# Loading the stacks of the first and the last item of a two-layer transformer in two halves of the heads

## The edit

For item 0 of layer 0 and item 31 of layer 1 (the first and the last of the 64), the six loads of 192 KB become six of 96 KB for heads 0 to 7 and then six of 96 KB for heads 8 to 15, which count on a semaphore of their own. For the last item the lower six wait only until the second scoring of the item four before has passed half of its chunks, the upper six until all of them. The first scoring waits for the upper half ahead of the first chunk that reads head 8. Whoever waits for the loads of these two items (the next item's load, the store four items later) waits for both semaphores.

```diff
+        self.in_halves = NB - 1 if index else 0
...
+            def load_heads(it, lo, hi, loaded):
+                for third in range(NPART):
+                    rows = slice(third * NPART * HD, (third + 1) * NPART * HD)
+                    cols = slice(lo * T, hi * T)
+                    sp.dma_start(qstack[rows, it.n, cols], stack_rows(it.n, 0, lo, hi)).then_inc(loaded, 16)
+                    sp.dma_start(kstack[rows, it.n, cols], stack_rows(it.n, NPART + third, lo, hi))\
+                        .then_inc(loaded, 16)
+
+            def wait_for_stacks(it):
+                sp.wait_ge(it.layer.sig.stacks_loaded, it.count(16 * NLOADS))
+                sp.sem_inc(apart, 1)
+                if it.b == it.layer.in_halves:
+                    sp.wait_ge(it.layer.sig.upper_loaded, 16 * NLOADS)
+                    sp.sem_inc(apart, 1)
...
+                halves = it.b == it.layer.in_halves
                 old = it.before(4)
-                if old:
+                if old and halves:
+                    sp.wait_ge(old.layer.sig.b_scored, old.count(old.layer.NBC, old.layer.NBC // 2))
+                    sp.sem_inc(apart, 1)
+                elif old:
                     sp.wait_ge(old.layer.sig.b_scored, old.count(old.layer.NBC))
...
-                    sp.wait_ge(last.layer.sig.stacks_loaded, last.count(16 * NLOADS))
-                    sp.sem_inc(apart, 1)
-                for third in range(NPART):
...
+                    wait_for_stacks(last)
+                load_heads(it, 0, H // 2 if halves else H, sig.stacks_loaded)
+                if halves:
+                    if old:
+                        sp.wait_ge(old.layer.sig.b_scored, old.count(old.layer.NBC))
+                        sp.sem_inc(apart, 1)
+                    load_heads(it, H // 2, H, sig.upper_loaded)
...
                 qt, heads, keys = layer.a_chunks[c]
+                if it.b == layer.in_halves and qt == 0 and heads[0] == H // 2:
+                    pe.wait_ge(sig.upper_loaded, 16 * NLOADS)
```

More of the change, by code:

```diff
@@ L102, in __init__ @@
             sem("part_rounded"), sem("part_taken"), sem("parts_ready"))
-        self.parts_stored, self.stacks_loaded = sem("parts_stored"), sem("stacks_loaded")
+        self.parts_stored, self.stacks_loaded, self.upper_loaded = (
+            sem("parts_stored"), sem("stacks_loaded"), sem("upper_loaded"))
         self.v_in_psum, self.v_ready = sem("v_in_psum"), sem("v_ready")
@@ L331, in _, with stack_rows @@
         def _(sp):
-            def stack_rows(n, first):
+            def stack_rows(n, first, lo=0, hi=H):
                 ap = scratch[n, first, :, :]
-                return bass.AP(ap.tensor, ap.offset, [[H * T, NPART * HD], [1, H * T]])
+                return bass.AP(ap.tensor, ap.offset + lo * T, [[H * T, NPART * HD], [1, (hi - lo) * T]])
+            def load_heads(it, lo, hi, loaded):
[11 more added lines that the diff above has]
+                    sp.sem_inc(apart, 1)
             def load_stacks(it):
                 sig = it.layer.sig
+                halves = it.b == it.layer.in_halves
                 old = it.before(4)
-                if old:
+                if old and halves:
+                    sp.wait_ge(old.layer.sig.b_scored, old.count(old.layer.NBC, old.layer.NBC // 2))
+                    sp.sem_inc(apart, 1)
+                elif old:
                     sp.wait_ge(old.layer.sig.b_scored, old.count(old.layer.NBC))
@@ L393, in store_parts @@
                 if old:
-                    sp.wait_ge(old.layer.sig.stacks_loaded, old.count(16 * NLOADS))
-                    sp.sem_inc(apart, 1)
+                    wait_for_stacks(old)
                 for slot, first, count in ((0, 0, 2 * NPART), (2 * NPART, NPART, NPART - 1)):
```

## The computation

```
x = x + attn0(layernorm(x))      # qkv = x @ w_in.T + b; softmax(q k^T / sqrt(8)) v; w_out
x = x + ffn0(layernorm(x))       # base linear + the low-rank adapter of the expert whose
                                 # autoencoder rebuilds this sequence best (argmin over 8)
x = x + attn1(layernorm(x))      # rotary embedding, causal softmax, W_proj
x = x + ffn1(layernorm(x))       # sigmoid(xr @ W_r.T) * (relu(xk @ W_k.T)^2 @ W_v.T), token shift
```

## Where the time went without the edit

| what | value |
|---|---|
| time, median of three runs | 1186.44 us (1185.82 to 1188.58) |
| the profiled execution's own time | 1181.86 us |
| its span | 1180.2 us |
| TensorE matmul busy | 1130.0 us, 96% of the span |
| VectorE busy | 952.5 us, 81% |
| ScalarE busy | 815.2 us, 69% |
| GpSimd busy | 588.1 us, 50% |
| mean granted clock | 0.994 of full speed |
| DMA, mean rate | 107 GB/s |

### Its profile

One profiled execution on the slowest core, in us unless ns is written; L12 is line 12 of the kernel. 1 busy time (PEld: TensorE's weight loads), 2 busy tenths in 40 slices (PEclk: granted clock), 3 DMA queues, 4 the chain that ended last, 5 costly groups with the idle time before them and its releaser, 6 DMA issues. The chain is left out here.

```text
span 1180.2 us, 37303 instructions
## 1 busy us (share of the span) xinstructions
PE 1130.0 (96%) x13132; PEld 809.1 (69%) x13132; DVE 952.5 (81%) x2399; ACT 815.2 (69%) x1793; POOL 588.1 (50%) x1131
## 2 busy tenths in 40 slices
PE   3999999999999999999999998999999999999995
PEld 2466677677777777777666676777777777777664
DVE  4878888888888888888886777889889998888753
ACT  2278767777777777767766666777777777777672
POOL 4433233232333323233232666777777777777662
PEclk9999999999999999999999999999999999999998
DMA  5865443434434343443424234445454555454400
GB/s 148 215 154 143 101 109 87 114 84 104 101 86 117 89 103 94 94 108 83 115 69 115 71 97 94 111 116 122 119 122 117 128 128 124 112 126 118 98 17 18
DMA packets 113707, 126.06 MB, mean 107 GB/s; under 512 B 15697, under 2 KB 103922, under 8 KB 104306
## 3 DMA queue, kind: packets, MB, share of 16 engines
q1 hardware_dynamic: 113090, 123.41, 43.2%
q10 hardware_dynamic: 432, 0.27, 0.1%
HBM read 84.32 MB, written 37.75 MB: 103 GB/s over the span
## 5 line engine op out<-in xcount | busy, mean ns | idle before, releaser
L593 ACT ACTIVATE probs<-b 128x512 f32<-128x512 f32 x896 | 530.0, 597 | 279.3 <-PE b L1097 275.1
L783 DVE TENSOR_REDUCE negmax<-a 128x2 f32<-128x512 f32 (+1 forms) x896 | 600.8, 682 | 126.4 <-PE a L1074 118.3
L1074 PE MATMUL a<-kstack,qstack 72*128 72x256 bf16 (+1 forms) x2048 | 353.5, 265 | 12.9 <-DMA kstack<-parts_scratch 9.3
L1097 PE MATMUL b<-qstack,kstack 75*128 75x256 bf16 (+1 forms) x2048 | 344.4, 259 | 2.2 <-ACT probs L593 1.8
L1074 PEld LDWEIGHTS a<-kstack,qstack 72*128 72x128 bf16 x2048 | 174.2, 99 | 123.2 <-DVE negmax L783 49.2
L1120 PE MATMUL o<-probs,vpad 128*32 128x256 f32 (+1 forms) x4096 | 246.7, 358 | 2.1 <-POOL probs L461 2.1
L461 POOL TENSOR_SCALAR_AFFINE_SELECT probs<-probs 128x256 f32<-128x256 f32 (+1 forms) x384 | 184.4, 489 | 80.9 <-ACT probs L593 77.8
L1097 PEld LDWEIGHTS b<-qstack,kstack 75*128 75x128 bf16 x2048 | 182.2, 97 | 27.4 <-ACT probs L593 5.3
L472 POOL TENSOR_TENSOR resid<-qk,parts 128x512 f32<-128x512 f32 x64 | 76.1, 1189 | 187.8 <-ACT parts L642 187.7
L1120 PEld LDWEIGHTS o<-probs,vpad 128*32 128x32 f32 x4096 | 109.3, 109 | 81.0 <-issue 16.2
L1071 PE MATMUL a<-mask,ident_bf 128*128 128x256 bf16 (+1 forms) x384 | 119.4, 311 | 2.2 <-DMA kstack<-parts_scratch 2.2
(11 more groups left out here) (137 smaller groups left out, 1684.5 us busy)
## 6 DMA issues: line engine op xcount, KB each, us to landing
qstack<-parts_scratch SPq DMA_DIRECT2D x192, 192.0 KB
kstack<-parts_scratch SPq DMA_DIRECT2D x192, 192.0 KB
parts_scratch<-parts SPq DMA_DIRECT2D x64, 384.0 KB, 2.6
parts_scratch<-parts SPq DMA_DIRECT2D x64, 128.0 KB, 2.5
out_dram<-x_sb SPq DMA_DIRECT2D x32, 128.0 KB, 7.0
x_sb<-in_x_dram SPq DMA_DIRECT2D x7, 512.0 KB, 4.2
qstack<-maxT SPq DMA_DIRECT2D x64, 24.0 KB
w_late<-in_w_late_dram SPq DMA_DIRECT2D x2, 672.5 KB, 5.7
```

The source lines that it names most:

```text
L593: nc.scalar.activation(probs[:, layer.probs_at(it.n, c), :], bank_b[c % 2][:, :], ACT.Exp)\
L783: nc.vector.tensor_reduce(out=negmax[:, it.n % 2, qt, heads[0]:heads[-1] + 1], in_=bank_a[c % 2][:, :].rearrange("p (h k) -> p h k", k=key ...
L1074: mm = nc.tensor.matmul(ps[:, i * keys:(i + 1) * keys], qstack[0:KROWS, it.n, h * T + qt * P:h * T + qt * P + P], kstack[0:KROWS, it.n, h ...
L1097: mm = nc.tensor.matmul(bank_b[c % 2][:, i * nq:(i + 1) * nq], kstack[0:KROWS + MROWS, it.n, h * T + kt * P:h * T + kt * P + P], qstack[0: ...
```

## A guess before measuring

The prediction took TensorE, VectorE and ScalarE to bound the kernel between its ends, with load waits of 9.35 and 2.18 us there: 1186.4 - 2.5 (start) - 1.2 (end) = 1182.7 us, 8 times in 10 between 1179.5 and 1185.8 us.

## On the chip

Run time stayed within half a per cent, down by 0.32%.

| | before | after |
|---|---|---|
| median of 22 runs each, us | 1185.80 (1181.12 to 1189.70) | 1181.59 (1178.78 to 1186.27) |
| ratio, 95% interval | | 0.9968 (0.9956 to 0.9980) |
| the profiled execution's own time, us | 1181.86 | 1180.05 |
| its span, us | 1180.2 | 1178.3 |
| TensorE matmul busy, us | 1130.0 | 1132.3 |

The change makes the kernel faster by 3.8 us by the ratio (0.0032 x 1186), by 4.2 us in the medians. Single executions of either kernel differ by 7 to 9 us, so one pair of traces can show a mechanism but not its mean worth.

What follows compares the result with a forecast made beforehand.

Steps and rivals of the forecast that it cites:

- Half of the bytes are there at 24 us, 3.5 us earlier: At the start: with some 2 us of latency, half of item 0's bytes land after about 5.5 us, 3.5 us earlier.
- Item 1's load then becomes the new wait, so that 2 to 3.5 us are kept, likeliest 2.5: At the start: item 1's load, waiting for all of item 0, limits the gain to 2.5 us, between 2 and 3.5.
- The forecast's own limit: At the start: the step can come about 2.2 us earlier before item 1's load, landing at about 38 us, becomes a wait.
- The earlier release of the buffer gives nothing: At the end: no gain, as the load was issued 5 us after the store of its own parts, which it waited for.
- The later carry_max (the small DMA of the row maxima) may take some of the end's gain: At the end: six more issues of about 0.4 us push carry_max from 1109.76 to about 1112 us; item 61's second scoring needs it.
- The end gives 1.2 us, 2.2 us at most: Near the end: halving may remove the 2.18 us wait, less carry_max's delay; counted 1.2 us, between 0.3 and 2.2.

## Review

### Why the prediction was right in its sum and too narrow at the end

The main cause of the measured gain (1185.80 to 1181.59 us, ratio 0.9968, interval 0.9956 to 0.9980) is the shorter wait for the first item's loads: TensorE waited 5.79 us for them and not 9.35 us, two new waits of 0.24 and 1.53 us came in its place, and the next item's scoring began 1.75 us earlier. Three pairs of kernels that differ in the first item's loads (one pair also in the early release of the buffer, which gave nothing that shows) bear it out in the times. The mean of all executions (with a 95% interval worked out from their spread) fell by 2.2 us (0.5 to 3.9) when only the first item was put in halves, by 2.9 us (0.7 to 5.1) when the last item was in halves on both sides, and by 4.9 us (1.4 to 8.4) when TensorE was kept busy in the first scorings on both sides. In medians the first of these pairs is not clear of nothing (ratio 0.9985, 0.9967 to 1.0004). In the traces of the third pair the lead was 2.18 us at item 2 and 2.2 us at item 37 of 64; it was down to 0.07 us at item 60, most of it lost where TensorE's clock fell in one of the two executions.

The last item's share is smaller and not clear of nothing. Alone it gave 1.1 us (ratio 0.9991, 0.9973 to 1.0009).

- The forecast was 1182.7 us, between 1179.5 and 1185.8 us, and faster. The time was 1181.59 us.
- "Half of the bytes are there at 24 us, 3.5 us earlier": right. The first scoring began at 24.05 us, 3.49 us earlier.
- "Item 1's load then becomes the new wait, so that 2 to 3.5 us are kept, likeliest 2.5": that wait came, with 1.53 us, but its reason was misread. The load was said to wait for the whole of item 0. The trace shows that the store of its own parts ended its wait, a store that took 5.2 us to land before and 4.6 us after, beside a median of 2.5 us. So the load was issued at 28.66 us and not at 28.86 us, hardly earlier. The forecast's own limit was 2.2 us, and it gave no reason for counting 2.5 us and more. In the traces 1.75 us were kept in the profiled execution, 1.5 to 2.3 us in the others; the means of 2.2 and 2.9 us are too wide to tell these sizes apart.
- "The earlier release of the buffer gives nothing": right. With the stricter wait put back, the load waited only for the store of its own parts (3.9 us), and the ratio was 0.9971 beside 0.9968.
- "The later carry_max (the small DMA of the row maxima) may take some of the end's gain": right as a mechanism. It cost no wait in the profiled execution of the change, 0.56 us with the last item alone in halves, and 1.67 us in the kernel without the early release.
- "The end gives 1.2 us, 2.2 us at most": here the prediction failed in its upper bound for a single execution. It took the 2.18 us wait to be all that could be won, and left out TensorE's clock. The granted clock had been 1.00 while TensorE was at work; after the 2.18 us of standing still it was 0.77 and 0.81 in two stretches of 4 us, and in stretches of 1 us it was 0.50 from 1119 to 1121 us, which is the half level of 1.2 GHz. There 16 matmuls took 1.51 us, not 0.86 us. When the same wait was filled with nine matmuls and the loads left as they were, the clock stayed at 1.00 and the scoring came to its fourth chunk of heads after 3.58 us, not 5.27 us. So this wait cost 1.69 us more than itself. The Trainium skill, page "TensorE: Matmul & The Clock Gate", section "Part 1: The HAM clock gate (the "warmup" mystery)", says that the array runs at half its clock until activity releases it; the trace agrees, with the granted clock of 0.50 and with 1.51 and 0.86 us for the same 16 matmuls. In the profiled executions of the two kernels the end gave 4.0 us: the stage of the last item's first scoring took 29.17 us, not 33.14 us.
- The prediction also took the wait at the end as a fixed thing. With whole loads it was 2.18 us and 1.59 us in two executions and absent in two others, in which the load followed its parts' store by 3.1 us and not by 4.6 to 5.0 us. The slow matmuls add to the term and the absent waits take from it, and the sum held neither. That the term of 1.2 us is near the 1.1 us in the times is luck, as far as the interval (3.2 us faster to 1.1 us slower) tells at all.
- The prediction saw nothing of the clock at the start. In the profiled executions of the two kernels the first 1.76 us of lead became 1.82 us of lag two items later, as two groups of 16 matmuls took 1.94 us each and not 1.07 us. The halved start does not decide this: an execution of a kernel with the same start had all its groups at 1.07 us and led by 2.66 us there, and one of a kernel with the whole start had its first group at 1.94 us.

What stays open: what decides, from one execution to the next, when TensorE's clock rises at the start (three traces with a halved start and three with a whole one are too few to say whether halving makes a late rise more frequent) and how long a store takes to land; why the clock fell after one stand of 1.45 us and not after another; and the exact shares of the two ends.

### What to carry to other kernels

A load that a stage must wait for alone, with nothing to overlap, is worth splitting by what the consumer reads first, but the gain is capped by the next load in the queue and by what that load waits for: read the start of the following item, not only the wait that goes. Count a wait of TensorE with the matmuls behind it: here 2.18 us of standing still cost 1.69 us more in slow matmuls. Where one end of a kernel varies by some us from execution to execution, a single pair of traces gives the mechanism and can give the wrong shares (the end gave 4.0 us in the pair, 1.1 us in the times), so measure the halves of a change alone and in several runs.

### What the runs showed of the hardware that was not expected

- The rise of TensorE's clock at the start is not at a fixed time. In the six traces without added matmuls in the first scorings, the first group of 16 matmuls with the values that took 1.07 us, and not 1.94 us, began at 58.59, 70.31 and 70.67 us with a halved start and at 61.11, 61.25 and 67.49 us with a whole one. The column of the granted clock does not show it in every trace: before and after the change it read 1.00 in all stretches from 54 to 66 us, while the same 16 matmuls took 1.07 us in one and 1.94 us in the other; in the kernel with the last item's wait filled by nine matmuls it read 0.50 from 54 to 58 us and 0.72 from 58 to 62 us. So at the start the durations of like matmuls were read for the rate, and not that column.
- 768 columns of useless matmuls per chunk in the first scorings made the kernel before faster: 1182.81 us beside 1186.81 us, ratio 0.9973 (0.9952 to 0.9994). In the trace, matmuls on two heads fell from 0.60 to 0.38 us at 35.5 us, and carry_max of item 1 came 4.05 us earlier.
- Twelve loads of 96 KB were no slower than six of 192 KB: the upper half of item 0 had landed when its chunk was scored at 27.14 us, where the six whole loads, issued at nearly the same time, let the first scoring begin at 27.54 us.
- Like stands of TensorE did not cost alike. All eight traces have a stand of about 1.45 us that ends between 730 and 740 us; the two matmuls behind it took 0.67 us in six executions and 1.19 us in two, where the next stretches had a granted clock of 0.74 (first item in halves) and 0.63 (first item whole).
